# Scores alternately in the two row halves of the array, with sixteen wide passes ahead of the first turned scores

### What is the reference?

```python
# layer 0, per batch b (8), head h (16); T = 256 positions, Dh = 8
Q, K, V = proj(Wq), proj(Wk), proj(Wv)                 # (B, H, T, Dh)
att = einsum('bhqd,bhkd->bhqk', Q, K) / sqrt(Dh) + b[0]
att = att * mask + (1 - mask) * -1e30
y = einsum('bhqk,bhkd->bhqd', softmax(att), V)
x = x + y
# layer 1: h' = GRU(x_t, h), uses h @ W_hh     layer 2: uses tanh(q) @ coupling.T
# layer 3: attention again, x = x + ...
```

### What was edited?

Heads are taken in the order 0, 2, 1, 3, 4, 6, 5, 7, ..., so that the heads at distance two lie in different row halves. The matmuls of the turned and of the plain scores are issued alternately, after the waits of both. Sixteen matmuls of 128 rows x 512 columns, whose result nothing reads, are issued ahead of the first turned scores: one with each of the plain scores 8 to 15, then eight. The splitting of the two weights moves from VectorE to GpSimd; VectorE only copies the turned coupling out of PSUM.

```diff
+HEADS = [4 * (g // 4) + (0, 2, 1, 3)[g % 4] for g in range(H)]
...
+            pool.wait_ge(rec_loaded, 6 * 16)
+            weight_step = 0
+            for src, rst, parts in ((whh[:], whh_rest, whh_parts), (cpl_whole[:], cpl_rest, cpl_parts)):
+                if weight_step:
+                    pool.wait_ge(prep_ready, 1)
+                nc.gpsimd.tensor_copy(parts[:, 0, :, :], src).then_inc(weight_parts, 1)
+                pool.wait_ge(weight_parts, weight_step + 1)
+                nc.gpsimd.tensor_tensor(rst, src, parts[:, 0, :, :], ALU.subtract).then_inc(weight_parts, 1)
+                pool.wait_ge(weight_parts, weight_step + 2)
+                nc.gpsimd.tensor_copy(parts[:, 1, :, :], rst).then_inc(weight_parts, 1)
+                pool.wait_ge(weight_parts, weight_step + 3)
+                nc.gpsimd.tensor_tensor(parts[:, 2, :, :], rst, parts[:, 1, :, :], ALU.subtract).then_inc(weight_parts, 1)
+                weight_step += 4
...
-            for src, rst, parts in ((cpl_ps, cpl_rest, cpl_parts), (whh[:], whh_rest, whh_parts)):
...
+            n = step(nc.vector.tensor_copy(cpl_whole[:], cpl_ps))
...
             def place(m):
-                h, b = divmod(m, B)
-                return b, 64 * (h % 2), h // 2
+                g, b = divmod(m, B)
+                return b, 64 * (HEADS[g] % 2), HEADS[g] // 2
...
-            def scores(m):
+            def scores_wait(m):
 
                 b, at, hp = place(m)
-                if m % (2 * B) == 0:
+                if b == 0:
                     pe.wait_ge(qk_stacked[hp], 12 * 16)
...
+            def scores_half(m, t):
+                b, at, hp = place(m)
+                mm = nc.tensor.matmul(s_bank[m % 3][:, D * t:D * t + D], qs[at:at + ROWS, hp, b, P * t:P * t + P],
+                                      ks[at:at + ROWS, hp, b, :], start=True, stop=True)
+                if t == 1:
+                    mm.then_inc(s_ready, 1)
...
+            def stream(n):
+
+                for _ in range(n):
+                    nc.tensor.matmul(st_bank[0], qk_parts[1][:, 0, 0:P], qk_parts[1][:, 0, 512:1024], start=True, stop=True)
+
             max_turns, y_turns = [0], [0]
             for m in range(LEAD):
-                scores(m)
+                scores_wait(m)
+                for t in range(2):
+                    scores_half(m, t)
+                if m >= B:
+                    stream(1)
                 if m == B + 3:
                     turn_max(0)
+            stream(8)
...
                 if n < NHEAD:
-                    scores_t(n)
+                    scores_t_wait(n)
                 if n + LEAD < NHEAD:
-                    scores(n + LEAD)
+                    scores_wait(n + LEAD)
+                for t in range(2):
+                    if n < NHEAD:
+                        scores_t_half(n, t)
+                    if n + LEAD < NHEAD:
+                        scores_half(n + LEAD, t)
...
+            pe.wait_ge(weight_parts, 8)
             pe_gru(pe, 0, 0, JT)
```

More of the change, by code:

```diff
@@ L113, in build @@
         cpl = sb("cpl", [P, HALF, D])
-        cpl_rest = norm
+        cpl_rest = norm[:]
+        cpl_whole = sb("cpl_whole", [P, HALF, D])
         cpl_parts = sb("cpl_parts", [P, PARTS, HALF, D], BF16)
@@ L208, in build @@
             sem("y_copied"), sem("y_turned"), sem("recip_ready"), sem("ynorm_ready"), sem("x1_ready"), sem("xs_ready"))
+        weight_parts = sem("weight_parts")
         cols_tr, cpl_tr, prep_step, prep_ready = sem("cols_tr"), sem("cpl_tr"), sem("prep_step"), sem("prep_ready")
@@ L422, in add_y @@
             def add_y(r):
-                h, at = r // PER_HEAD, GROUP * (r % PER_HEAD)
+                h, at = HEADS[r // PER_HEAD], GROUP * (r % PER_HEAD)
                 pool.wait_ge(ynorm_ready, r + 1)
@@ L544, in max_stack @@
                 act.wait_ge(nmx_stored, 16 * (h + 1))
-                at = 64 * (h % 2) + MAX_ROW
-                act.dma_start(qs[at:at + 2 * DH + 1:DH, h // 2, :, :].rearrange("p b t -> p (b t)"), nmx_dram[h]).then_inc(nmx_stacked[h % 2], 16)
+                at = 64 * (HEADS[h] % 2) + MAX_ROW
+                act.dma_start(qs[at:at + 2 * DH + 1:DH, HEADS[h] // 2, :, :].rearrange("p b t -> p (b t)"), nmx_dram[h]).then_inc(nmx_stacked[h % 2], 16)
             def exponentials(n):
                 act.wait_ge(st_ready, n + 1)
+                if n == 0:
+                    act.wait_ge(weight_parts, 4)
                 if n >= PT_SLOTS and n % GROUP == 0:
@@ L1019, in scores, with scores_t_wait @@
                     pe.wait_ge(mx_ready, m - 2)
[L1020 to L1025, removed]
+            def scores_half(m, t):
[4 more added lines that the diff above has]
+                    mm.then_inc(s_ready, 1)
+            def scores_t_wait(n):
                 b, at, hp = place(n)
@@ L1034, in scores_t, with scores_t_half @@
                     pe.wait_ge(pt_ready, n - 1)
[L1035 to L1038, removed]
+            def scores_t_half(n, t):
+                b, at, hp = place(n)
+                mm = nc.tensor.matmul(st_bank[n % 2][:, D * t:D * t + D], ks[at:at + ROWS, hp, b, P * t:P * t + P],
+                                      qs[at:at + ROWS, hp, b, :], start=True, stop=True)
+                if t == 1:
+                    mm.then_inc(st_ready, 1)
             def weighted(r):
-                h, at = r // PER_HEAD, GROUP * (r % PER_HEAD)
+                h, at = HEADS[r // PER_HEAD], GROUP * (r % PER_HEAD)
                 pe.wait_ge(pt_ready, GROUP * (r + 1))
```

### Where does the old version spend its time?

One profiled execution on the slowest core, in us unless ns is written; L12 is line 12 of the kernel. 1 busy time (PEld: TensorE's weight loads), 2 busy tenths in 40 slices (PEclk: granted clock), 3 DMA queues, 4 the chain that ended last, 5 costly groups with the idle time before them and its releaser, 6 DMA issues.

```text
span 1004.4 us, 48644 instructions
## 1 busy us (share of the span) xinstructions
PE 789.6 (79%) x18376; PEld 628.2 (63%) x18376; DVE 804.0 (80%) x5686; ACT 432.8 (43%) x2049; POOL 453.9 (45%) x2205
## 2 busy tenths in 40 slices
PE   4588999977777777777777777777777777777797
PEld 2344444434777767767777777777777677677574
DVE  5765465511999999999999999999999999999466
ACT  3245454444444444444444444444444444444331
POOL 2211121112565665665565555555655656655100
PEclk9668586698555555555555555555555555555699
DMA  8233000000000000000000000000000000000000
GB/s 221 90 104 111 5 4 4 3 3 1 3 5 4 4 4 4 3 5 4 4 4 5 3 5 4 4 4 5 4 5 4 4 4 5 4 4 4 3 11 31
DMA packets 9954, 17.57 MB, mean 17 GB/s; under 512 B 3450, under 2 KB 6328, under 8 KB 9592
## 3 DMA queue, kind: packets, MB, share of 16 engines
q1 hardware_dynamic: 8456, 13.03, 4.6%
q10 hardware_dynamic: 1264, 1.44, 0.4%
HBM read 4.62 MB, written 1.26 MB: 6 GB/s over the span
## 4 chain that ended last, share of the span: by engine, by line
DVE 59%; PE 22%; ACT 10%; issue 6%; DMA 2%; POOL 1%; SPq 0%; ACTq 0%; POOLq 0%; DVEq 0%
DVE tst L647 7%; DVE tst L651 6%; ACT tst L483 5%; DVE cub L656 5%; DVE base L664 5%; PE psum L1050 4%; DVE u L642 4%; PE psum L1036 4%; DVE p L667 4%; DVE gsum L636 4%; ACT rz L465 3%; PE psum L1021 3%; DVE q L670 3%; PE psum L1106 2%; PE psum L946 2%
## 5 line engine op out<-in xcount | busy, mean ns | idle before, releaser
L946 PE MATMUL psum<-tst,cpl_parts 128*128 128x8 bf16 x12288 | 412.2, 169 | 155.6 <-ACT tst L483 155.3
L946 PEld LDWEIGHTS psum<-tst,cpl_parts 128*128 128x128 bf16 x12288 | 370.9, 105 | 188.8 <-ACT tst L483 187.9
L930 PE MATMUL psum<-hst,whh_parts 128*128 128x24 bf16 (+2 forms) x4608 | 158.8, 174 | 7.1 <-DVE hst L632 2.7
L930 PEld LDWEIGHTS psum<-hst,whh_parts 128*128 128x128 bf16 x4608 | 143.3, 104 | 15.0 <-ACT psum L461 3.2
L847 DVE TENSOR_REDUCE mx<-psum 128x2 f32<-128x512 f32 x128 | 86.5, 688 | 65.9 <-PE psum L1021 65.5
L483 ACT ACTIVATE tst<-q 128x16 f32<-128x16 f32 x256 | 55.3, 216 | 178.1 <-DVE q L670 178.1
L647 DVE TENSOR_TENSOR tst<-tst 128x16 f32<-128x16 f32 x512 | 94.1, 184 | 28.9 <-ACT tst L483 19.8
L651 DVE TENSOR_TENSOR tst<-tst 128x16 f32<-128x16 f32 x512 | 98.5, 192 | 0.1
L664 DVE SCALAR_TENSOR_TENSOR base<-cub,lin 128x16 f32<-128x16 f32 x512 | 86.0, 168 | 0.2
L486 ACT ACTIVATE sq<-q 128x16 f32<-128x16 f32 x384 | 78.6, 205 | 0.0
L465 ACT ACTIVATE rz<-gsum 128x32 f32<-128x32 f32 x128 | 29.4, 229 | 103.9 <-DVE gsum L636 103.9
(11 more groups left out here) (174 smaller groups left out, 1550.0 us busy)
## 6 DMA issues: line engine op xcount, KB each, us to landing
qs<-q_parts SPq DMA_DIRECT2D x48, 64.0 KB, 2.0
ks<-k_parts SPq DMA_DIRECT2D x48, 64.0 KB, 2.0
mask<-in_cond ACTq DMA_DIRECT2D x1, 1024.0 KB, 5.2
xn<-in_x SPq DMA_DIRECT2D x1, 1024.0 KB, 7.3
qs<-fill SPq DMA_DIRECT2D x2, 512.0 KB, 7.5
ks<-fill SPq DMA_DIRECT2D x2, 512.0 KB, 10.7
result<-qs SPq DMA_DIRECT2D x8, 128.0 KB, 1.7
whh<-in_L_cond_W_hh SPq DMA_DIRECT2D x1, 768.0 KB
```

Source lines behind the costliest of these rows:

```text
L930: mm = nc.tensor.matmul(gh_ps[:, j, 0:g, :], whh_parts[:, w, k, P * j:P * j + P], h_up[:, 0:g, k, :], start=(w == 0 and k == 0), stop=(w = ...
L946: mm = nc.tensor.matmul(couple_ps[:, o, :], cpl_parts[:, w, k, P * o:P * o + P], t_up[:, g, k, :], start=(g == 0 and w == 0 and k == 0), s ...
```

### How fast was the old version?

| what | before |
|---|---|
| median of 3 runs | 1007.82 us |
| profiled execution: its time / its span | 1006.15 us / 1004.4 us |
| busy TensorE, VectorE, ScalarE, GpSimd | 789.6, 804.0, 432.8, 453.9 us |
| first plain scores / first row maximum | 39.6 / 44.1 us |
| VectorE splits the two weights (eight operations) | 34.9 to 43.0 us |
| first turned scores / first projection of the GRU's input | 55.2 / 220.4 us |
| granted TensorE clock, 50-75, 75-100, 100-125, 125-150 us | 0.64, 0.83, 0.50, 0.85 |
| granted TensorE clock, 150-175, 175-200, 200-225 us | 0.70, 0.64, 0.91 |
| granted clock in the recurrence, 250 us and later | 0.50 |

### What was predicted before the run?

TensorE was taken to pace the attention loop: 26 groups at 3.6 us and 6 at 4.8 make 122, plus 8 of stalls 130, 35 less than 165; perhaps 1 us lost ahead; 973 us predicted, range 953 to 1000.

### Faster or slower?

The edit saved 3.4% of the run time.

The kernel takes 977.59 us, the median of four runs (972.72 to 984.12), against 1009.87 us in four runs before (1007.72 to 1021.42): a ratio of 0.9662, 95% interval 0.9565 to 0.9759. Runs of one kernel differ by some 4% in this study, and the slower ones mostly show a lower granted clock, which is what the change acts on; so all runs count here, and the clock stands beside a time where two are compared.

A forecast was written before the change was run, and what follows sets the result against it.

The forecast's parts named there:

- two score matmuls in opposite halves run side by side: Attention loop: a step's score matmuls overlap, costing 0.43 us instead of 0.86 at the low clock, 0.22 instead of 0.44 high.
- most groups would have the high clock, 26 of 32: Attention loop: 26 groups of four steps at the high clock, 6 at the low, against about sixteen each before.
- the sixteen passes ahead help to get there: Ahead of the attention loop: sixteen wide passes, with both row halves filled, make the clock high in most groups.
- a group at the high clock falls to 3.5 or 3.6 us: Attention loop: four steps fall from 3.75 us to about 3.5, VectorE's four row maxima and division preventing 2.9; summed at 3.6.
- a group at the low clock falls from 6.62 to about 4.8 us: Attention loop: four steps at the low clock get 1.7 us shorter through overlapping score matmuls.
- the loop takes 130 us, stalls included: Attention loop: 122 us of groups plus some 8 us of row-max round-trip stalls through DRAM, 35 us less than 165.
- the stretch ahead loses perhaps 1 us: Ahead of the loop: VectorE sheds about 7 us, but GpSimd's slower splitting and the ninth score leave no gain.
- The rival to the forecast: Attention loop: no overlap, low clock, all 32 groups at 6.62 us, 212 us, about 1054 in all; slower by over 2%: 0.05.

### Why was the prediction right, and where it missed?

The forecast of 973 us (953 to 1000) held, with 977.59 measured, and in part by luck: two errors of the sum cancelled. The loop gained 41 us instead of 35, and the stretch ahead of it lost 9.2 us instead of 1.

The main cause is the granted clock. In the loop it went from 0.72 to 0.97, and the loop from 165.2 to 124.3 us. What holds it up is that the turned and the plain scores lie in opposite row halves. With the heads in natural order and all else kept, the score matmuls ran one after another, the clock was 0.76, the loop 160.2 us and the kernel 1007.09. This is a matter of how often: of fourteen runs in natural order two took under 1000 us (976.46 and 983.05, at 0.626 and 0.619 over the span), and of twelve in the changed order none over 992.60. With 128-row passes added to most steps of the natural order the clock was 0.94 without any overlap, and the loop 153.9 us although it did more, in one profile each. By the prices of a group, the high clock without pairs would give 36 to 38 of the 41 us, and the pairs at the old clock 22 (estimates that overlap). Why opposite halves hold the clock up is not shown.

- That two score matmuls in opposite halves run side by side: right. Their starts lie at most 0.01 us apart; in the same half they lie 0.11 us apart at the high clock and about 0.21 at the low.
- That most groups would have the high clock, 26 of 32: right in kind, and too cautious. About 7.5 us of the loop were at the low level, the time of two groups or less.
- That the sixteen passes ahead help to get there: wrong for the time. Without them the kernel took 974.15 us, no longer than with them. The loop with them, whose first groups are then at the high clock, was 7.4 us shorter, about 3 of them from these first groups, and it started 7.9 us later.
- That a group at the high clock falls to 3.5 or 3.6 us, with VectorE's four maxima as the bound: this step missed. Two groups take 7.50 us, 3.75 each, and the bound is the round from weighted sums over turned scores, exponentials and the copy on ScalarE to the next weighted sums. The price before, 3.75, was also read off one group; two neighbours took 7.94, so the fall was from 3.97.
- That a group at the low clock falls from 6.62 to about 4.8 us: 5.18 was measured, in the first groups of the kernel without the passes.
- That the loop takes 130 us, stalls included: 124.3. Its terms erred both ways. Some 30 groups at 3.75 us and two at 5.18 are about 123 us (an estimate), so there were four fewer groups at the low clock than forecast, and hardly 2 us of stalls instead of 8.
- That the stretch ahead loses perhaps 1 us: this step missed most, with 9.2 us. The kernel with natural order and no passes started its loop at 54.5 us. With the passes alone added it started 4.3 later, since half of them stand alone on TensorE. With the new head order alone it started 2.0 later, since the second pair of heads is needed after eight scores and no longer after sixteen. With both it started 9.9 later. The remaining 3.6 are put down to VectorE's four masked scalings, which took 10.52 us instead of 2.48 while GpSimd split the first weight: the ninth score came 3.5 us later than in the kernel without the passes, which has the same order and had 2.48. No run isolates this term, and as only one of six profiles with the splitting on GpSimd shows it, the other runs of the kernel may lack it.

The rival to the forecast, that no overlap comes about and the clock stays low throughout (1054 us), didn't happen: the longest run of the changed kernel took 984.12 us.

### What carries over to other kernels?

Where TensorE paces a loop and the granted clock changes within it, price a step at both levels and ask first what would keep the higher one: here moving half of the 64-row matmuls to the other row half was worth 3% of the kernel, by the estimates more through the clock than through the time that a pair saves. Such a gain is one of frequency: with all else of the change kept, the natural order of heads reached 976.46 us too, but seldom, so several runs of each kernel are needed to see it. Two groups or more belong in the price of a step, as neighbours differ. And work put ahead of a loop to raise the clock is to be charged in full where nothing hides it: the sixteen passes put off the loop by 4.3 us and saved about 3 us in its first groups.

### What was not expected of the hardware?

Times of the unchanged kernel spread from 993.64 to 1033.06 us in fifteen runs, with mean clocks from 0.601 down to 0.565; the kernel without the passes spread only from 971.51 to 978.45 in four. In natural order with two added 128-row passes per step, ten runs spread only from 1005.49 to 1012.12, at 0.623 to 0.631. A high clock in the loop seems to take out the spread as well as the time; but the changed kernel with the weights split on VectorE still spread from 971.88 to 992.60, as its clock fell at times.

A fuller TensorE did not have the higher clock here. Before, between 100 and 125 us, it was busy for 24.69 of 25.00 us at a clock of 0.50; after, it was busy for 91.71 of the loop's 124.27 us at 0.97.

In the profile after, VectorE's scalings (two inputs in SBUF) lasted until GpSimd had split the first weight, 10.52 us for 2.48 us of work, where GpSimd's first cast began at 12.49, ahead of them. In the kernel without the passes the scalings began first, at 12.83, and kept their 2.48 us, while GpSimd's cast took 3.75 instead of 1.46. The Trainium skill, "SBUF — State Buffer", section "Who interferes with whom", says that a VectorE instruction with two SBUF inputs contends with a GpSimd instruction that reads SBUF, and that issue order decides who blocks; these two traces agree. A third does not, by the starts that it shows. In natural order with one added pass per step, GpSimd's cast began first and the scalings still kept their 2.48 us:

```profile
12.56 4.08 POOL L405 CAST whh_parts<-whh 128x1536 bf16<-128x1536 f32 x1 [7.48 <-DMA whh<-in_L_cond_W_hh]
...
12.84 2.48 DVE L802 SCALAR_TENSOR_TENSOR xm<-xn,mask 128x512 f32<-128x512 f32 x4
```

So contention is shown, and what decides who waits stays open. Of six profiles with the splitting on GpSimd, one shows the long form.
